# Four input transfers in place of eleven, two small steps moved to GpSimd, and other counts of zero matmuls in a gated cross-attention layer

## The chip, the cores and the metric

The kernel runs on one Trainium2 chip, on all 8 NeuronCores. Each core computes one of the eight batch elements and holds its own copy of all weights; the cores exchange nothing. The metric is the device time of the slowest core in microseconds. Most executions agree within 0.3%.

## What is computed

For each batch element `x` is 128 tokens (the "width") by 256 columns, `ctx_2048` the same shape. Cut to what matters:

```python
# attention: 16 heads of 8 rows each; the 256 columns attend to each other
q = layernorm(x).reshape(16, 8, 256);  k = v = ctx_2048.reshape(16, 8, 256)
weight = softmax(einsum('bct,bcs->bts', q * s, k * s), axis=-1)   # s = 8 ** -0.25
x = x + tanh(g_xattn) * einsum('bts,bcs->bct', weight, v).reshape(128, 256)
# feed-forward: 8 experts of 176, the 2 best of the 2 best groups, and a shared one of 352
h = layernorm(x);  scores = softmax(h @ gate_weight.T)
x = x + tanh(g_ffn) * (sum over kept experts of w * (silu(h @ g.T) * (h @ u.T)) @ d.T
                       + (silu(h @ sg.T) * (h @ su.T)) @ sd.T)
```

All of it is float32. Where the kernel uses TensorE's one-pass float32r form it splits a number into a rounded high part and a low part, so that the sum of a few products has the accuracy wanted.

## The kernel before

It is written without a scheduler: each engine has one hand-written list of instructions, and semaphores tie the lists together. An engine runs its list strictly in order, so an instruction that waits holds all that stand behind it.

**Layout of the attention.** The 16 heads are four groups of four; a head has 32 partitions (`ROW`), three copies of its 8 rows and two rows that carry the negated maximum in a high and a low part. `qs` and `ks` are the stacked queries and keys of a group: the first copy is the rounded value, another copy what the rounding left. A group is made by ScalarE or GpSimd in three steps: normalise (`q`, queries alone), scale and round (`qn`, `kn`), add (`qs`, `ks`). Group 0 is normalised with statistics taken from its own stacked rows `x0` (L507 to L519), so that the first scores can start early. The other groups use the statistics of the tokens `xtok` (L516 to L527), which GpSimd spreads over the rows (L299) and TensorE puts into place by a matmul with a selection matrix (`spread_statistics`, L781); ScalarE copies the result into `rows_rm` (L405).

**Pairs.** The scores are worked through in eight pairs of heads, p = 0 to 7. For each pair TensorE computes the scores (`scores(p)`, L706), VectorE reduces them to negated maxima and splits these (`maxima(p)`, L533), TensorE adds the maxima to the queries (`shift_queries(p)`, L736, with the rounded identity `identr`; `shift_maxima(p)`, L753), ScalarE copies the shifted queries out (`shifted_queries(p)`, L416), TensorE computes the scores less their maximum, transposed (`shifted_scores(p)`, L718), ScalarE takes the exponentials (`exponentials(p)`, L420), and TensorE multiplies by the values (`values`, L765). At the end the attention is turned, divided by the sums, and x1 is centred (`centre`, L564) for the feed-forward, whose first matmuls (L890) wait for it.

**GpSimd's list.** After the small statistics it makes the keys and queries of groups 1 to 3 (L304 to L318), the values (L335), the centred input (L344), then splits the weights (L349, L353), with the residuals of the attention (L360) in between.

**Zero matmuls.** `busy(n)` issues n matmuls of 256 columns on a tile of zeros (L685); their results are not used. `FILL_SHIFT[p]` adds as many to `shift_queries(p)`. TensorE's list starts so (L815 to L833), the count in brackets: busy(17), wait for x0's statistics, busy(4), wait for x0's reciprocal deviation, busy(4), wait for the normalised queries, busy(3), wait for their rounded copy, busy(3), scores(0), busy(3), spread_statistics, scores(1), busy(6), input_mean, shift_queries(0), shift_maxima(0), busy(4), shifted_scores(0).

**Transfers.** Before the weights eleven transfers are issued, nine by SyncE (L269 to L277) and two by ScalarE (L392, L393): the rows of group 0 (`x0`, `y0`), the tokens, the constants (identity, selection matrix, masks), rows 1 of x and of y, the other rows, the two gates, and the transposed y and x. Five weight blocks (L279) and the down weights (L280) follow on SyncE.

## Time and profile before

| | us |
|---|---|
| median of 3 runs (lowest, highest) | 51.74 (51.70, 52.01) |
| the profiled execution | 51.66 |
| its span, slowest core (all cores) | 49.8 (48.7 to 49.8) |
| TensorE matmul busy on the page's core | 44.6 |
| GpSimd busy | 35.7 |
| VectorE busy | 31.3 |
| ScalarE busy | 28.1 |

The span runs from a core's first to its last instruction; 1.86 us of the execution lie around it. The rows further down come from core 7, the slowest, unless another core is named. In them PE is TensorE's matmuls and PEld its weight loads, DVE is VectorE, ACT ScalarE and POOL GpSimd; L691 is line 691 of the kernel. Tiles of one prefix share a name in the profile: `rounded` is the tile that holds qn, qs, qm, kn and ks, `x` in `x0st<-x` is x0, `ST` is ST2. TensorE's busy time contains the zero matmuls, and starts of neighbouring matmuls tell its pace better than the modelled durations.

### The profile page before, as it was taken

What the parts mean: (1) busy time and instruction counts of PE and PEld (TensorE: products, weight loads), DVE (VectorE), ACT (ScalarE), POOL (GpSimd) and SP (SyncE); (2) the same over time, 40 slices, a digit from 0 to 9 for tenths busy, and PEclk for the clock granted to TensorE, in tenths of its full rate; (3) what the DMA queues carried; (4) which work ended last, traced back from release to release, by engine and by line L of the source; (5) the groups of instructions that cost most, each with busy time, mean ns of one, the idle gap of its engine ahead of it and who ended that gap; (6) DMA issues with size and microseconds to landing.
All of it is one profiled execution on the core that took longest, in us unless ns stands there. A gap on an engine that the chain in (4) does not pass through costs nothing.

```text
span 49.7 us, 979 instructions; the slowest of 8 cores (48.7 to 49.8 us)
## 1 busy us (share of the span) xinstructions
PE 44.6 (90%) x335; PEld 35.4 (71%) x335; DVE 31.3 (63%) x96; ACT 28.1 (56%) x52; POOL 35.7 (72%) x45
## 2 busy tenths in 40 slices
PE   0999999999999999999998989999999999999600
PEld 0999997888777555554623756688998999998200
DVE  2408842995999969991341685389989994730300
ACT  0654630796967887697584459399397634213000
POOL 5201468058998999999999999999999999900000
PEclk9999999999999999999999999999999999999999
DMA  0299698999999999997982000000000000000020
GB/s 0 26 298 275 156 182 255 362 309 298 327 308 366 325 337 349 338 300 219 288 288 105 0 7 0 0 0 0 0 0 0 0 7 0 0 0 0 0 86 20
DMA packets 2596, 7.25 MB, mean 146 GB/s; under 512 B 416, under 2 KB 1568, under 8 KB 2464
## 3 DMA queue, kind: packets, MB, share of 16 engines
q1 hardware_dynamic: 2304, 6.94, 46.6%
q10 hardware_dynamic: 288, 0.26, 1.6%
q8 instruction: 2, 0.03, 0.3%
q14 instruction: 2, 0.02, 0.1%
HBM read 7.07 MB, written 0.13 MB: 145 GB/s over the span
## 4 chain that ended last, share of the span: by engine, by line
PE 51%; POOL 32%; issue 5%; DVE 3%; ACT 3%; POOLq 0%; DVEq 0%; ACTq 0%
PE ST L687 14%; POOL wgu_lo L353 13%; POOL wgu_hi L349 7%; PE S L890 5%; PE S L898 4%; PE S L900 4%; PE S L899 4%; POOL rounded L318 3%; PE MR L934 3%; PE MR L929 3%; PE MR L928 3%; PE MR L930 3%; PE ST L914 3%; POOL q L308 2%; POOL rounded L304 2%
## 5 line engine op out<-in xcount | busy, mean ns | idle before, releaser
L353 POOL TENSOR_TENSOR wgu_lo<-wgu,wgu_hi 128x512 fp32r<-128x512 f32 (+2 forms) x8 | 13.4, 1694 | 0.2
L535 DVE TENSOR_REDUCE S<-S 128x4 f32<-128x1024 f32 x8 | 9.8, 1225 | 1.7 <-PE S L691 1.7
L687 PE MATMUL ST<-idle 128*128 128x256 f32 x44 | 8.9, 374 | 1.2 <-DVE idle L501 1.2
L687 PEld LDWEIGHTS ST<-idle 128*128 128x128 f32 x44 | 8.1, 279 | 1.4 <-DVE idle L501 1.2
L422 ACT ACTIVATE probs<-ST 128x1024 f32<-128x1024 f32 x7 | 7.2, 1025 | 1.5 <-PE ST L696 1.3
L366 POOL TENSOR_TENSOR rounded<-wd,wd_hi 128x512 fp32r<-128x512 f32 (+2 forms) x4 | 6.7, 1717 | 0.0
L696 PE MATMUL ST<-rounded 32*128 32x256 f32 x32 | 4.0, 325 | 0.3
L898 PE MATMUL S<-wgu_hi,cT_hi 128*128 128x256 f32 (+1 forms) x12 | 4.1, 343 | 0.0
L762 PE MATMUL AV<-probs,vt 128*32 128x256 f32 x48 | 3.8, 390 | 0.1
L691 PE MATMUL S<-rounded 32*128 32x256 f32 x32 | 3.9, 321 | 0.0
L318 POOL TENSOR_TENSOR rounded<-q,rounded 128x256 fp32r<-128x256 f32 x3 | 2.2, 731 | 2.3 <-ACT rounded L411 2.0
L900 PE MATMUL S<-wgu_hi,cT_lo 128*128 128x256 f32 (+1 forms) x12 | 3.8, 313 | 0.0
L899 PE MATMUL S<-wgu_lo,cT_hi 128*128 128x256 f32 (+1 forms) x12 | 3.7, 312 | 0.0
L349 POOL CAST wgu_hi<-wgu 128x960 fp32r<-128x960 f32 (+2 forms) x4 | 3.5, 864 | 0.0
L928 PE MATMUL MR<-wd_hi,rounded 128*128 128x256 f32 x11 | 3.4, 312 | 0.0
L696 PEld LDWEIGHTS ST<-rounded 32*128 32x128 f32 x32 | 2.5, 183 | 1.2 <-issue 0.7
L458 ACT ACTIVATE wd_hi<-wd 128x512 fp32r<-128x512 f32 (+2 forms) x4 | 3.1, 785 | 0.0
L929 PE MATMUL MR<-rounded 128*128 128x256 f32 x11 | 3.1, 281 | 0.0
L930 PE MATMUL MR<-wd_hi,hT_lo 128*128 128x256 f32 x11 | 3.1, 280 | 0.0
L294 POOL TENSOR_TENSOR x0rs<-x0ve,mhalf 128x1 f32<-128x1 f32 x1 | 0.6, 649 | 3.2 <-DVE x0ve L511 3.2
L890 PE MATMUL S<-wgu,cT 128*128 128x360 f32 (+1 forms) x8 | 2.6, 472 | 0.2 <-DVE cT L569 0.2
L475 ACT ACTIVATE probs<-S,fhalf 128x256 f32<-128x256 f32 (+2 forms) x4 | 2.2, 540 | 1.1 <-PE S L900 1.1
(147 smaller groups left out, 103.1 us busy)
## 6 DMA issues: line engine op xcount, KB each, us to landing
wd<-wd_dram SPq DMA_DIRECT2D x1, 1792.0 KB, 20.0
wgu<-wgu_dram SPq DMA_DIRECT2D x2, 512.0 KB, 13.9
wgu<-wgu_dram SPq DMA_DIRECT2D x1, 960.0 KB, 10.6
wgu<-wgu_dram SPq DMA_DIRECT2D x1, 832.0 KB, 12.3
wgu<-wgu_dram SPq DMA_DIRECT2D x1, 712.0 KB, 8.3
ys<-ys_dram SPq DMA_DIRECT2D x1, 256.0 KB, 5.5
xs<-xs_dram SPq DMA_DIRECT2D x1, 256.0 KB, 6.6
cst<-consts_dram SPq DMA_DIRECT2D x1, 170.0 KB, 4.6
```

The lines of the kernel that those rows point to most:

```text
L349: pool.tensor_copy(wgu_hi[:, split_columns(j, up)], wgu[:, part_columns(j, up)]).then_inc(wgu_high, 1)
L353: pool.tensor_tensor(wgu_lo[:, dst], wgu[:, part_columns(j, up)], wgu_hi[:, dst].bitcast(F32), ALU.subtract).then_inc(wgu_split, 1)
L366: pool.tensor_tensor(wd_lo[:, c, :], wd[:, c, :], wd_hi[:, c, :].bitcast(F32), ALU.subtract).then_inc(wd_split, 1)
L422: act.activation(probs[:, 2 * p:2 * p + 2, :, :].rearrange("p h c t -> p (h c t)"), whole(ST2), ACT.Exp).then_inc(exp_done, 1)
L535: dve.tensor_reduce(maxima_of(p), S[p % 2][:, :, :].rearrange("p h (c s) -> p (h c) s", s=L), AX.X, ALU.max, negate=True).then_inc(s_max, 1)
L687: pe.matmul(ST2[:, 0, 0:256], idle[:, 0:128], idle[:, :], start=True, stop=True)
L696: return pe.matmul(ST2[:, n, L * c:L * c + L], ks[r, p // 2, 128 * c:128 * c + 128], qm[r, p // 2, :], start=True, stop=True)
L890: mm = pe.matmul(bank, cT[:, c, :], w[:, c, :], start=(c == 0), stop=(c == TC - 1))
L898: pe.matmul(bank, cT_hi[:, c, :], high[:, c, :], start=(c == 0), stop=False)
L899: pe.matmul(bank, cT_hi[:, c, :], low[:, c, :], start=False, stop=False)
L900: mm = pe.matmul(bank, cT_lo[:, c, :], high[:, c, :], start=False, stop=(c == TC - 1))
L928: pe.matmul(y_bank, hT_hi[:, c, :], wd_hi[:, c, :], start=(c == 0), stop=False)
```

## The change

- The eleven transfers ahead of the weights become four, all issued by SyncE: `x0`; `early` (tokens, the two constant blocks that the row statistics need, the gates, y0: 647 columns a row); `pair` (rows 1 of x and y, identity and masks: 720 columns); `rest` (the other rows of x and y and both transposed inputs: 1536 columns). The bytes are the same but for a few; the host packs them.
- GpSimd adds the first keys (`ks[:, 0]`) and computes w's shift, both before on VectorE. VectorE aggregates the token statistics ahead of normalising q0.
- On ScalarE the gates' tanh moves forward, the keys of group 1 go behind qn0, the rounded identity behind qn1, and the copy of the input mean ahead of shifted_queries(0), the keys of group 2 behind it.
- The input mean has another bank, and shift_queries(2) instead of (1) waits for its copy.
- TensorE's list starts with busy(15), wait for x0's reciprocal deviation, busy(3), wait for the normalised queries, busy(3), wait for their rounded copy, busy(3), scores(0), busy(2), spread_statistics, scores(1), busy(5), input_mean, busy(5), shift_queries(0), busy(1), shift_maxima(0). `FILL_SHIFT` goes from (0, 2, 3, 2, 1, 0, 0, 0) to (0, 3, 3, 3, 2, 1, 0, 0).

```diff
--- before.py
+++ after.py
@@ -32,9 +32,12 @@
 M_HI, M_LO = 24, 25
 VCOL = 32
 
-C_ID, C_SEL, C_L4, C_L8, C_OWN = 0, 128, 256, 272, 336
-C_ALL = 340
-FILL_SHIFT = (0, 2, 3, 2, 1, 0, 0, 0)
+C_ID, C_L4, C_L8 = 0, 128, 144
+C_ALL = 208
+E_OWN, E_SEL, E_GATES = L, L + GROUPS, L + GROUPS + 128
+E_Y = E_GATES + 2
+E_ALL = E_Y + L + 1
+FILL_SHIFT = (0, 3, 3, 3, 2, 1, 0, 0)
 SHIFT_IN_AV = (0, 1, 3)
 
 
...
@@ -230,7 +240,7 @@
         tokens_of = (slice(0, 64), slice(64, 96), slice(96, 128))
         mean_tokens = (slice(0, 96), slice(96, 128))
         means = (S[1][:, 1, 0:96], AV[:, 0, 0:32])
-        input_means = AV[:, 1, W:2 * W]
+        input_means = MR[:, 1, 0:W]
         row_statistics = AV[:, 1, 0:2 * GROUPS]
         x1_bank = MR[:, 0, :]
         sc, gs_too, m8_too = MR[:, 0, 0:8], MR[:, 0, 8:12], MR[:, 0, 16:24]
@@ -267,14 +277,9 @@
         @block.sync
         def _(sp):
             sp.dma_start(x0[:, :], x0_dram).then_inc(x0_in, 16)
-            sp.dma_start(xtok[:, :], x).then_inc(x_in, 16)
-            sp.dma_start(cst[:, :], consts).then_inc(const_in, 16)
-            sp.dma_start(xs[:, 0, :], xs_dram[:, 0, :]).then_inc(x1_in, 16)
-            sp.dma_start(ys[:, 1:, :], ys_dram[:, 1:, :]).then_inc(ys_in, 16)
-            sp.dma_start(xs[:, 1:, :], xs_dram[:, 1:, :]).then_inc(xs_in, 16)
-            sp.dma_start(gates[:, :], gates_in_dram.partition_broadcast(128)).then_inc(gates_in, 16)
-            sp.dma_start(vtok[:, :, :], yT).then_inc(v_in, 16)
-            sp.dma_start(xTsb[:, :, :], xT).then_inc(xT_in, 16)
+            sp.dma_start(early[:, :], early_dram).then_inc(early_in, 16)
+            sp.dma_start(pair[:, :], pair_dram).then_inc(pair_in, 16)
+            sp.dma_start(rest[:, :], rest_dram).then_inc(rest_in, 16)
             for j in range(NB):
                 sp.dma_start(wgu[:, block_columns(j)], wgu_dram[:, block_columns(j)]).then_inc(w_in[j], 16)
             sp.dma_start(wd[:, :, :], wd_dram).then_inc(wd_in, 16)
@@ -292,20 +297,24 @@
             pool.wait_ge(mhalf_set, 1)
             pool.wait_ge(x0_ve, 1)
             pool.tensor_tensor(x0rs[:, :], x0ve[:, :], mhalf[:, :], ALU.pow).then_inc(x0_rstd, 1)
+            pool.wait_ge(early_in, 16)
+            pool.wait_ge(kn_done, 1)
+            pool.tensor_tensor(ks[:, 0, :], y0, kn[:, 0, :].bitcast(F32), ALU.add).then_inc(ks_ready[0], 1)
             pool.wait_ge(w_ve, 1)
             pool.tensor_tensor(wrm[:, 0:1], wve[:, :], mhalf[:, :], ALU.pow).then_inc(w_rstd, 1)
-            pool.wait_ge(const_in, 16)
+            pool.wait_ge(w_rstd, 1)
+            pool.tensor_scalar(wrm[:, 1:2], wrm[:, 0:1], wmv[:, 0:1], -1.0, ALU.mult, ALU.mult).then_inc(w_shift, 1)
+            pool.wait_ge(early_in, 16)
             pool.wait_ge(w_shift, 1)
             pool.tensor_tensor(wmr[:, :, :], wrm[:, :].unsqueeze(1).to_broadcast([W, GROUPS, 2]),
-                               cst[:, C_OWN:C_OWN + GROUPS].unsqueeze(2).to_broadcast([W, GROUPS, 2]),
-                               ALU.mult).then_inc(w_spread, 1)
+                               own_rows.unsqueeze(2).to_broadcast([W, GROUPS, 2]), ALU.mult).then_inc(w_spread, 1)
 
             def stacked_keys(g):
-                pool.tensor_tensor(ks[:, g, :], ys[:, g - 1, :], kn[:, g, :].bitcast(F32), ALU.add).then_inc(ks_ready[g], 1)
+                pool.tensor_tensor(ks[:, g, :], y_rows(g), kn[:, g, :].bitcast(F32), ALU.add).then_inc(ks_ready[g], 1)
 
             def normalised_queries(g):
                 pool.wait_ge(rows_done, 1)
-                pool.tensor_scalar(q[:, g, :], xs[:, g - 1, :], rows_rm[:, g, 0:1], rows_rm[:, g, 1:2],
+                pool.tensor_scalar(q[:, g, :], x_rows(g), rows_rm[:, g, 0:1], rows_rm[:, g, 1:2],
                                    ALU.mult, ALU.add).then_inc(q_done, 1)
 
             def scaled_queries(g):
@@ -317,20 +326,19 @@
                 pool.wait_ge(qn_done, g)
                 pool.tensor_tensor(qs[:, g, :], q[:, g, :], qn[:, g, :].bitcast(F32), ALU.add).then_inc(qs_ready[g], 1)
 
+            pool.wait_ge(pair_in, 16)
+            pool.wait_ge(kn_done, 2)
+            stacked_keys(1)
+            pool.wait_ge(pair_in, 16)
             pool.tensor_scalar(wdiag[:, :], ident, wmv[:, 0:1], float(L), ALU.mult, ALU.mult).then_inc(w_diag, 1)
-            pool.wait_ge(y1_in, 16)
-            pool.wait_ge(kn_done, 2)
-            pool.wait_ge(qs_ready[0], 1)
-            stacked_keys(1)
             stacked_queries(1)
-            pool.wait_ge(xs_in, 16)
+            pool.wait_ge(rest_in, 16)
             normalised_queries(2)
             scaled_queries(2)
             stacked_queries(2)
-            pool.wait_ge(ys_in, 16)
             pool.wait_ge(kn_done, 3)
             stacked_keys(2)
-            pool.wait_ge(v_in, 16)
+            pool.wait_ge(rest_in, 16)
             pool.wait_ge(gates_done, 1)
             pool.tensor_scalar(vt[:, :, :, 0:CH], vtok[:, :, :].rearrange("p c (h d) -> p c h d", d=CH),
                                tg[:, 0:1], 1.0, ALU.mult, ALU.mult).then_inc(vt_set, 1)
...
@@ -389,29 +396,27 @@
 
         @block.scalar
         def _(act):
-            act.dma_start(y0[:, :], y0_dram).then_inc(y0_in, 16)
-            act.dma_start(ys[:, 0, :], ys_dram[:, 0, :]).then_inc(y1_in, 16)
             act.wait_ge(zero_set, 1)
             act.activation(warm[:, :], zero[:, :], ACT.Exp)
-            act.wait_ge(y0_in, 16)
-            act.activation(kn[:, 0, :], y0[:, 0:L], ACT.Copy, scale=sgk).then_inc(kn_done, 1)
-            act.wait_ge(y1_in, 16)
-            act.activation(kn[:, 1, :], ys[:, 0, :], ACT.Copy, scale=sgk).then_inc(kn_done, 1)
+            act.wait_ge(early_in, 16)
+            act.activation(kn[:, 0, :], y0, ACT.Copy, scale=sgk).then_inc(kn_done, 1)
+            act.activation(tg[:, :], gates, ACT.Tanh).then_inc(gates_done, 1)
             act.wait_ge(q0_done, 1)
             act.activation(qn[:, 0, :], q[:, 0, :], ACT.Copy, scale=sgq).then_inc(qn0_done, 1)
-            act.wait_ge(const_in, 16)
-            act.activation(identr[:, :], ident, ACT.Copy).then_inc(identr_set, 1)
+            act.wait_ge(pair_in, 16)
+            act.activation(kn[:, 1, :], y_rows(1), ACT.Copy, scale=sgk).then_inc(kn_done, 1)
             act.wait_ge(rows_mm, 1)
             act.activation(rows_rm[:, :, :].rearrange("p g n -> p (g n)"), row_statistics, ACT.Copy).then_inc(rows_done, 1)
-            act.wait_ge(x1_in, 16)
             act.wait_ge(rows_done, 1)
-            act.activation(q[:, 1, :], xs[:, 0, :], ACT.Identity, scale=rows_rm[:, 1, 0:1],
+            act.activation(q[:, 1, :], x_rows(1), ACT.Identity, scale=rows_rm[:, 1, 0:1],
                            bias=rows_rm[:, 1, 1:2]).then_inc(q_done, 1)
             act.wait_ge(q_done, 1)
             act.activation(qn[:, 1, :], q[:, 1, :], ACT.Copy, scale=sgq).then_inc(qn_done, 1)
+            act.wait_ge(pair_in, 16)
+            act.activation(identr[:, :], ident, ACT.Copy).then_inc(identr_set, 1)
 
             def scaled_keys(g):
-                act.activation(kn[:, g, :], ys[:, g - 1, :], ACT.Copy, scale=sgk).then_inc(kn_done, 1)
+                act.activation(kn[:, g, :], y_rows(g), ACT.Copy, scale=sgk).then_inc(kn_done, 1)
 
             def shifted_queries(p):
                 act.wait_ge(m_t, p + 1)
@@ -426,15 +431,13 @@
                 act.wait_ge(st_mm, p + 1)
                 act.activation(probs[:, 2 * p:2 * p + 2, c, :], ST2[:, :, L * c:L * c + L], ACT.Exp).then_inc(exp_done, 1)
 
-            act.wait_ge(ys_in, 16)
-            scaled_keys(2)
-            shifted_queries(0)
             act.wait_ge(xmean_mm, 1)
             act.activation(xmean[:, :], input_means, ACT.Copy).then_inc(xmean_sb, 1)
+            shifted_queries(0)
+            act.wait_ge(rest_in, 16)
+            scaled_keys(2)
             exponentials(0)
             shifted_queries(1)
-            act.wait_ge(gates_in, 16)
-            act.activation(tg[:, :], gates[:, :], ACT.Tanh).then_inc(gates_done, 1)
             scaled_keys(3)
             exponentials(1)
             shifted_queries(2)
@@ -509,22 +512,18 @@
             dve.bn_aggr(x0mv[:, :], x0st[:, :]).then_inc(x0_mv, 1)
             dve.wait_ge(x0_mv, 1)
             dve.tensor_scalar(x0ve[:, :], x0mv[:, 1:2], EPS, float(CH), ALU.add, ALU.mult).then_inc(x0_ve, 1)
-            dve.wait_ge(y0_in, 16)
-            dve.wait_ge(kn_done, 1)
-            dve.tensor_tensor(ks[:, 0, :], y0[:, 0:L], kn[:, 0, :].bitcast(F32), ALU.add).then_inc(ks_ready[0], 1)
-            dve.wait_ge(x_in, 16)
-            dve.bn_stats(wst[:, :], xtok[:, :]).then_inc(w_bn, 1)
+            dve.wait_ge(early_in, 16)
+            dve.bn_stats(wst[:, :], xtok).then_inc(w_bn, 1)
+            dve.wait_ge(w_bn, 1)
+            dve.bn_aggr(wmv[:, :], wst[:, :]).then_inc(w_mv, 1)
             dve.wait_ge(x0_rstd, 1)
             dve.tensor_scalar(q[:, 0, :], x0[:, 0:L], x0mv[:, 0:1], x0rs[:, 0:1],
                               ALU.subtract, ALU.mult).then_inc(q0_done, 1)
-            dve.wait_ge(w_bn, 1)
-            dve.bn_aggr(wmv[:, :], wst[:, :]).then_inc(w_mv, 1)
             dve.wait_ge(w_mv, 1)
             dve.tensor_scalar(wve[:, :], wmv[:, 1:2], EPS, float(CH), ALU.add, ALU.mult).then_inc(w_ve, 1)
             dve.wait_ge(qn0_done, 1)
+            dve.wait_ge(q0_done, 1)
             dve.tensor_tensor(qs[:, 0, :], q[:, 0, :], qn[:, 0, :].bitcast(F32), ALU.add).then_inc(qs_ready[0], 1)
-            dve.wait_ge(w_rstd, 1)
-            dve.tensor_scalar(wrm[:, 1:2], wrm[:, 0:1], wmv[:, 0:1], -1.0, ALU.mult, ALU.mult).then_inc(w_shift, 1)
 
             def attention_copy(g):
                 dve.wait_ge(av_mm, g + 1)
...
@@ -739,6 +738,7 @@
                     pe.wait_ge(rows_done, 1)
                 elif p == 1:
                     pe.wait_ge(m_done, 1)
+                elif p == 2:
                     pe.wait_ge(xmean_sb, 1)
                 elif p == 3:
                     pe.wait_ge(m_done, 2)
...
@@ -809,26 +809,25 @@
             def input_mean():
                 pe.wait_ge(mean_set, 1)
                 pe.wait_ge(w_diag, 1)
-                pe.wait_ge(rows_done, 1)
                 pe.matmul(input_means, mean_of[:, :], wdiag[:, :], start=True, stop=True).then_inc(xmean_mm, 1)
 
             pe.wait_ge(idle_set, 1)
-            busy(17)
-            pe.wait_ge(x0_bn, 1)
-            busy(4)
+            busy(15)
             pe.wait_ge(x0_rstd, 1)
-            busy(4)
+            busy(3)
             pe.wait_ge(q0_done, 1)
             busy(3)
             pe.wait_ge(qn0_done, 1)
             busy(3)
             scores(0)
-            busy(3)
+            busy(2)
             spread_statistics()
             scores(1)
-            busy(6)
+            busy(5)
             input_mean()
+            busy(5)
             shift_queries(0)
+            busy(1)
             shift_maxima(0)
             busy(4)
             shifted_scores(0)
...
-            "y0_dram": np.ascontiguousarray(np.concatenate([yr[:, 0], sgk], axis=1)),
-            "xs_dram": np.ascontiguousarray(xr[:, 1:]),
-            "ys_dram": np.ascontiguousarray(yr[:, 1:]),
-            "x_dram": np.ascontiguousarray(xb),
-            "xT_dram": np.ascontiguousarray(xb.T.reshape(TC, 128, W).transpose(1, 0, 2)),
-            "yT_dram": np.ascontiguousarray(yb.T.reshape(TC, 128, W).transpose(1, 0, 2)),
+            "early_dram": np.ascontiguousarray(np.concatenate([xb, row_constants(), gates, yr[:, 0], sgk], axis=1)),
+            "pair_dram": np.ascontiguousarray(np.concatenate([xr[:, 1], yr[:, 1], constants()], axis=1)),
+            "rest_dram": np.ascontiguousarray(np.concatenate(
+                [xr[:, 2:].reshape(128, -1), yr[:, 2:].reshape(128, -1), yT, xT], axis=1)),
             **shared,
         })
     nc = bacc.Bacc("TRN2", target_bir_lowering=False, num_devices=1)
```

## Rows read from the trace of the kernel before

**Rows 1.** Cores: us from the first to the last instruction, mean granted TensorE clock
```profile
core 5: 48.7 us, clock 0.999
...
core 7: 49.8 us, clock 1.000
```

**Rows 2.** Chain that ended last, core 7: start us, us, what
```profile
1.18 6.68 PE ST L687 x31
...
9.91 0.52 ACT rounded L411
...
10.56 0.73 POOL rounded L318
```

**Rows 3.** Timeline, core 7, head: start us, us, engine, line, operation [idle before]
```profile
3.65 0.43 DVE L507 BATCH_NORM_STATS2 x0st<-x 128x6 f32<-128x256 f32 x1 [1.81 <-DMA x<-x_dram]
...
4.63 0.69 POOL L294 TENSOR_TENSOR x0rs<-x0ve,mhalf 128x1 f32<-128x1 f32 x1 [3.06 <-DVE x0ve L511]
...
5.36 0.41 DVE L518 TENSOR_SCALAR q<-x,x0mv,x0rs 128x256 f32<-128x256 f32 x1
...
6.35 0.43 DVE L525 TENSOR_TENSOR rounded<-q,rounded 128x256 fp32r<-128x256 f32 x1 [0.30 <-ACT rounded L401]
...
7.59 0.72 POOL L304 TENSOR_TENSOR rounded<-ys,rounded 128x256 fp32r<-128x256 f32 x1
...
7.79 0.50 PE L691 MATMUL S<-rounded 32*128 32x256 f32 x4
...
8.22 0.62 PE L687 MATMUL ST<-idle 128*128 128x256 f32 x3
```

**Rows 4.** Windows, 4 to 5 us, core 7, then core 5: stretch, us, busy (x)
```profile
4.00:5.00 1.00, 1.00 (x7) 1.00 (x7) 0.83 (x4) 0.37 (x1) 0.36 (x1) 1.00 1.03 162
4.00:5.00 1.00, 1.00 (x9) 1.00 (x9) 0.85 (x3) 0.36 (x2) 0.77 (x1) 1.00 0.98 214
```

**Rows 5.** Timeline, core 5: head, first shifted scores, first mean
```profile
4.57 0.42 DVE L516 BATCH_NORM_STATS2 wst<-xtok 128x6 f32<-128x256 f32 x1
...
6.67 0.50 PE L691 MATMUL S<-rounded 32*128 32x256 f32 x4
...
10.16 0.50 PE L696 MATMUL ST<-rounded 32*128 32x256 f32 x4
...
26.59 0.69 PE L806 MATMUL S<-aT,mean_of 128*128 128x96 f32 x4
```

**Rows 6.** Timeline, core 7, end of attention
```profile
28.05 0.60 POOL L360 TENSOR_TENSOR x1T<-aT,x0T 128x64 f32<-128x64 f32 x2
...
28.28 0.63 PE L806 MATMUL AV<-aT,mean_of 128*128 128x32 f32 x4
```

**Rows 7.** Timeline, core 2: first scores, first shifted scores, first mean
```profile
6.69 0.50 PE L691 MATMUL S<-rounded 32*128 32x256 f32 x4
...
10.42 0.51 PE L696 MATMUL ST<-rounded 32*128 32x256 f32 x4 [0.20 <-ACT rounded L418]
...
26.86 0.69 PE L806 MATMUL S<-aT,mean_of 128*128 128x96 f32 x4
```

**Rows 8.** Timeline, core 0: the token statistics
```profile
5.83 0.43 DVE L516 BATCH_NORM_STATS2 wst<-xtok 128x6 f32<-128x256 f32 x1 [0.84 <-DMA xtok<-x_dram]
```

**Rows 9.** Timeline, core 7, shifts of pairs 0 and 1 (PEld: weight loads)
```profile
6.53 0.31 ACT L403 ACTIVATE identr<-cst 128x128 fp32r<-128x128 f32 x1 [0.22 <-DMA cst<-consts_dram]
...
10.27 0.36 PE L749 MATMUL AV<-rounded,identr 128*128 128x256 f32 x1
...
10.36 0.31 PEld L756 LDWEIGHTS AV<-identr,mxs 128*128 128x128 f32 x2
...
10.84 0.38 ACT L418 ACTIVATE rounded<-AV 64x256 fp32r<-64x256 f32 x1
...
11.41 0.17 DVE L543 TENSOR_TENSOR mxs<-S,mxs 128x4 fp32r<-128x4 f32 x1
...
12.29 0.31 PEld L756 LDWEIGHTS AV<-identr,mxs 128*128 128x128 f32 x2
```

## What the change will do

> **What bounds the kernel now.** I read the cores first: they lie between 48.7 and 49.8 us, and the time of a run is that of the slowest, so what counts is the worst core, not the mean [rows 1]. The chain of waits comes next. On core 7 it begins with 31 zero matmuls in one piece, 6.68 us, and only then the first scores; from there it goes over the row statistics and ScalarE to GpSimd's first sum of queries [rows 2]. So the question for the head of the kernel is whether the data or the zero matmuls are late. The timeline answers it: VectorE has finished the stacked queries of group 0 at 6.35 + 0.43 = 6.78 us, and the scores that use them start at 7.79 [rows 3]. TensorE is a full microsecond late, and the fill is why: 6.68 / 31 = 0.215 us for 256 columns, against (8.22 - 7.79) / 4 = 0.108 us just behind it [rows 2, 3]. These are the two levels of the clock, 1.2 and 2.4 GHz. Core 5 has nine matmuls in the microsecond from 4 us where core 7 has seven [rows 4]: it reached the higher level sooner, and its first scores start at 6.67 [rows 5].
>
> The rest is a constant: 49.8 - 7.79 = 42.0 us on core 7 and 48.7 - 6.67 = 42.0 us on core 5 [rows 1, 3, 5]. The time is therefore "start of the first scores on the worst core, plus 42.0".
>
> What sets the 42.0? Two lines of work run side by side to the centring of x1: GpSimd, which ends its last residual at 28.05 + 0.60 = 28.65, and TensorE with ScalarE, whose last mean begins at 28.28 and ends at 28.91 [rows 6]. They are 0.26 us apart, so TensorE's line is the later by a little. Core 2 tests what a delay in it does. Its first scores start at 6.69, as on core 5, but ScalarE hands over the first shifted queries late and the first shifted scores begin at 10.42 instead of 10.16; 16 us later the mean is at 26.86 instead of 26.59 [rows 5, 7]. A delay of 0.26 us was still 0.27 us. There is no slack in TensorE's line; every 0.1 us put into it behind the first scores is paid.
>
> **The change, part by part.**
>
> *Zero matmuls ahead of the first scores: 31 become 24.* At 0.215 us each that is up to 7 x 0.215 = 1.5 us [rows 2], but the data now bind. Removing the first keys and rows 1 of the keys from ScalarE's queue leaves x0 alone on the engines; it may start VectorE some 0.3 us sooner than 3.65 [rows 3]. Against it, VectorE now aggregates the token statistics before it normalises q0, so q0 needs the transfer `early`, which carries 331 KB where xtok carried 131 KB. Bounds for its arrival: no better than 4.57, xtok's statistics on core 5 [rows 5]; as bad as 5.83, where core 0 waited 0.84 us for xtok [rows 8]. Ahead of it and in it lie 463 KB, against 525 KB in x0, y0, xtok and the first ys before, so I take no worse than before and for the worst of eight cores 5.1. From there: two statistics instructions 0.65 (bn_stats is 0.43 [rows 8]; the two and one small instruction took 4.63 - 3.65 = 0.98 [rows 3]), q0 0.41, then the six zero matmuls behind q0's wait, 6 x 0.215 = 1.29 at the lower level. First scores at 5.1 + 0.65 + 0.45 + 1.29 = 7.5; by the data alone 5.1 + 0.65 + (6.35 - 5.36) + 0.43 + 0.15 = 7.3 [rows 3]. I take 7.4: a gain of 0.4 us, between 0 (early at 5.5) and 1.0 (early at 4.6).
>
> *First keys' sum and w's shift on GpSimd.* The sum costs 0.72 there and 0.43 on VectorE [rows 3]. It starts when ScalarE's scaled keys are done, `early` + 0.55, and ends at `early` + 1.3, ahead of the stacked queries at `early` + 2.1: hidden, with 0.8 us to spare. The shift is a few hundred nanoseconds of GpSimd in place of 0.2 and two hand-overs; the statistics are spread only after the first scores, so it is hidden too. One zero matmul fewer ahead of the spread brings GpSimd's line 0.11 us forward. It is the earlier line already, so this earns nothing.
>
> *The rounded identity behind qn1.* Before, ScalarE copies it at 6.53, while nothing else is asked of it [rows 9]. Now it stands behind q1 and qn1: qn1 ends at 9.91 + 0.52 [rows 2], less the 0.11 and 0.1 by which the copy's start overlaps that end, the copy takes 0.31, and shift_queries(0) can start at about 10.57 where it started at 10.27. One more zero matmul stands between it and shift_maxima(0), 0.11. Together shift_maxima(0) moves from 10.36 to 10.79: +0.43 us [rows 9]. The five zero matmuls ahead of it (0.54 us) and the input mean fill just this wait, so they add little; the extra copy of the mean ahead of shifted_queries(0) ends in the same wait. ScalarE's copy of the shifted queries follows at once (10.84 before), and core 2 showed that they are on the path.
>
> *FILL_SHIFT.* Pairs 1, 3, 4 and 5 get one more zero matmul. For pair 1 the maxima are ready at 11.41 + 0.17 = 11.58 and TensorE turns them only at 12.29, when it is through with its fill [rows 9]: TensorE is late, not VectorE. Pairs 3 and 4 read the same in the timeline. For pair 5 ScalarE's exponential hides it. Three times 0.11 = +0.33 us; bounds 0 and 0.44.
>
> *Later transfers.* `pair` and `rest` carry what seven transfers did. `pair` is needed for the keys and queries of group 1, which ScalarE and GpSimd finish at 9.9 and 10.6 [rows 2], and lands, by the bytes, where cst and the first xs did. The weights move earlier if anything, and GpSimd comes to them only behind all keys and queries. Only core 2 lost time there (its 0.27), and it was not the worst core. Nothing, with a loss of some tenths if `rest` came after the shifted scores of pair 0.
>
> *Sum.* -0.4 + 0.43 + 0.33 = +0.4; a core whose clock rises as late as 7.4 us runs part of its first scores at the lower level, +0.1. The profiled execution took 51.66 us, 1.86 around the span of 49.8; its time becomes 51.66 + 0.5 = 52.2, and against the median of 51.74, 52.3 us.
>
> **The rivals.**
> *A late clock* (0.20). Fifteen fills end at 1.18 + 15 x 0.215 = 4.4, and x0's rstd is there at 4.63 + 0.69 = 5.32, with x0 sooner at 5.0 [rows 3]. TensorE then stands idle for 0.6 to 0.9 us in a stretch in which before it was busy on every core until the level rose. If the rise is put off on one core of eight to about 10 us, half of the 2 to 3.5 us behind the first scores is paid again: +1.0 to +1.75. Time 53.4 us. Against it: nothing in the trace shows what a pause ahead of the rise does, so it could be harmless.
> The Trainium skill (TensorE: Matmul & The Clock Gate, "What's actually happening") has the clock held at half by default and released by sustained activity; by that rule the pause delays the rise, by the sum above it costs nothing. The trace agrees as far as it goes: on cores 5 and 7 the rate doubled only after an unbroken run of matmuls.
> *The head wins and the fills are hidden* (0.26): faster. If `early` comes by 4.6 on all cores, the first scores start at 6.9 to 7.0 everywhere, and if VectorE's maxima rather than TensorE pace the pairs, the later fills cost nothing and some of the 0.43 is absorbed: -0.8 + 0.1, 51.0 us. It decides for faster once what is added behind the first scores is under 0.3 us. For it: VectorE's reductions run back to back in the middle. Against it: core 2.
> *A straggling `early`* (0.10). At 5.83 it puts the first scores at 8.1, and +0.3 + 0.76 gives 52.8 us.
> *The two cancel* (0.08): 51.7.
> The forecast itself has 0.36.
>
> **How the numbers follow.** The forecast's own range is 51.9 to 52.7. The range 51.0 to 53.4 takes in the fast rival's centre and the late clock's, and leaves out less than 2 in 10. What this kernel's measurement can tell from no change is 1%, 0.5 us. Faster by over 1% is nearly all of the fast rival: 0.25. Within 1%: two fifths of the forecast, the cancelling case, a little of the fast one: 0.27. Slower: the rest of the forecast, the clock and the straggler: 0.48.
>
> **What would show it.** In the profile after: first scores near 7.4 us on the worst core; the distance from there to the end 42.8 instead of 42.0; idle TensorE between 4.4 and 5.1; shift_queries(0) right behind ScalarE's identity copy; shift_maxima of pairs 1, 3 and 4 each later by 0.11 than the pair before it explains. I am wrong if 42.0 stays or shrinks, if the first scores start under 7.0 on all cores, or if a core still has 0.215 us per 256 columns beyond 8 us.

## The result and the profile after

The changed kernel is slower: 1.069 times the time of before, with an interval of 1.064 to 1.074. The ratio is taken over the two shorter of its four executions, 55.1 and 55.5 us, against a median of 51.7; the other two took 63.6 and 65.8 us, and they belong to the result, as will be seen. Of all executions of the kernel before, those that ran beside the experiments included, one took 53.95 us, with a lower clock on all four cores of one die; the others lie between 51.3 and 52.1 us. The profile shown here is of the one of 63.6 us, so its slowest core says how bad it gets, not what is usual.

The cores of the profile after (us from first to last instruction, mean granted clock) answer to [rows 1]:

```profile
core 0: 52.9 us, clock 1.000
...
core 2: 49.8 us, clock 1.000
...
core 5: 61.7 us, clock 0.751
```

Core 2 takes what cores took before. Core 0 is 3 us longer than the slowest core of before, and core 5 is 12 us longer. No instruction that the diff adds is anywhere near 12 us long. The mean clock of core 5 has the reason in it, 0.751.

The windows of core 5, with the granted clock as the third number from the end (the columns are those of [rows 4]):

```profile
5.00:8.00 3.00, 1.87 (x13) 1.32 (x12) 1.40 (x6) 1.62 (x4) 1.82 (x5) 1.00 0.97 281
8.00:20.00 12.00, 12.00 (x58) 10.39 (x59) 6.16 (x12) 5.25 (x11) 8.74 (x14) 0.50 0.99 320
20.00:38.00 18.00, 18.00 (x121) 10.47 (x123) 7.89 (x17) 8.59 (x14) 9.15 (x7) 0.50 0.30 101
39.00:50.00 11.00, 10.70 (x60) 8.66 (x57) 8.12 (x37) 7.79 (x15) 9.77 (x10) 1.00 0.00 1
```

From 8 to 38 us TensorE is, by the profile, busy without a break and has half its clock. From 39 us on it has all of it again. (Ahead of the first change of level the column prints 1.00 whatever the pace is, and so does the mean clock of a core; there only the distance of the starts tells the level.) On core 0 the same lower level lasts from the start to 13.7 us, although its mean clock reads 1.000. Which core is hit, and for how long, differs from one execution to the next.

What TensorE did ahead of the fall is in the timeline of core 5's head, to be read beside [rows 3]:

```profile
1.18 3.98 PE L686 MATMUL ST<-idle 128*128 128x256 f32 x18 [1.18 <-DVE idle L504]
...
2.84 0.43 DVE L510 BATCH_NORM_STATS2 x0st<-x 128x6 f32<-128x256 f32 x1 [1.00 <-DMA x<-x_dram]
...
3.82 0.56 POOL L299 TENSOR_TENSOR x0rs<-x0ve,mhalf 128x1 f32<-128x1 f32 x1 [2.24 <-DVE x0ve L514]
...
5.29 0.43 DVE L516 BATCH_NORM_STATS2 wst<-early 128x6 f32<-128x256 f32 x1 [1.62 <-DMA early<-early_dram]
...
5.85 0.38 DVE L520 TENSOR_SCALAR q<-x,x0mv,x0rs 128x256 f32<-128x256 f32 x1
...
6.28 1.17 PE L686 MATMUL ST<-idle 128*128 128x256 f32 x6 [1.13 <-DVE q L520]
...
7.38 0.50 PE L690 MATMUL S<-rounded 32*128 32x256 f32 x4
```

x0's statistics begin at 2.84, and its reciprocal deviation is there at 4.4, against 3.65 and 5.32 on core 7 before [rows 3]: x0 did come sooner (over the eight cores at 2.84 to 3.44, before at 3.25 to 3.88). `early` is the problem. VectorE has nothing to do for 1.62 us and takes the token statistics up at 5.29; q0, which needs none of `early`, stands behind them in VectorE's list and begins at 5.85. TensorE has used up 18 zero matmuls by 5.2 and stands idle until q0 is ready at 6.28. Its clock had risen at 4.7; at 8.1 it is taken back. On cores 0, 1 and 3 the pause came ahead of the rise, and there the clock rose only near 13.7 us. Core 3, with the zero matmuls behind q0 and the first scores at the lower level:

```profile
6.89 1.65 PE L686 MATMUL ST<-idle 128*128 128x256 f32 x6 [1.08 <-DVE q L520]
...
8.47 0.79 PE L690 MATMUL S<-rounded 32*128 32x256 f32 x4
```

On the eight cores `early` is taken up between 4.37 us (core 2) and 5.99 us (core 6), and the first scores start between 6.46 and 8.49 us, where before they started between 6.67 and 7.79.

Core 2, whose clock held, shows what the change costs without the clock ([rows 5] and [rows 7] are its like of before):

```profile
6.46 0.50 PE L690 MATMUL S<-rounded 32*128 32x256 f32 x4
...
7.44 0.51 ACT L407 ACTIVATE rounded<-pair,early 128x256 fp32r<-128x256 f32 x1 [1.58 <-DMA pair<-pair_dram]
...
9.32 0.46 PE L812 MATMUL MR<-wdiag,mean_of 128*128 128x128 f32 x2 [0.56 <-POOL wdiag L333]
...
11.26 0.50 PE L695 MATMUL ST<-rounded 32*128 32x256 f32 x4
...
28.05 0.69 PE L806 MATMUL S<-aT,mean_of 128*128 128x96 f32 x4
```

From the first scores to the first mean of x1's centring it is 28.05 - 6.46 = 21.59 us, against 19.92 on core 5 before [rows 5]. There is one new wait in it: `pair` landed late, so the keys of group 1 were scaled only at 7.44, GpSimd's list moved with them, and TensorE waited for the diagonal that GpSimd makes behind the keys (the input mean, at 9.32). The row counts 0.56 us of idle time from the modelled end of the matmul before; by the starts, five zero matmuls from 7.90 at 0.108 us each, it is 0.88 us. The other 0.8 us are the longer list.

### The profile page after: what moved, and what is told of

Its sections match the earlier page's. It is cut to its first block, busy times and chain, and to the rows that moved or that the text cites. A ratio compares the mean times of both kernels' runs of the same rounds, so it can differ in the third digit from the quotient of the medians.

```text
span 61.7 us, 971 instructions; the slowest of 8 cores (49.8 to 61.7 us)
## 1 busy us (share of the span) xinstructions
PE 56.4 (91%) x336; PEld 43.1 (70%) x336; DVE 31.0 (50%) x94; ACT 28.2 (46%) x52; POOL 36.7 (59%) x47
## 4 chain that ended last, share of the span: by engine, by line
PE 84%; DMA 7%; DVE 3%; issue 1%; ACT 1%; SPq 1%
PE AV L762 10%; PE ST L695 9%; PE ST L686 9%; DMA early<-early_dram 7%; PE S L690 5%; PE S L889 4%; PE MR L749 4%; PE MR L756 3%; PE S L899 3%; PE S L898 3%; PE S L897 3%; PE MR L762 3%; PE S L800 2%; PE MR L933 2%; PE MR L928 2%; PE MR L927 2%
## 5 line engine op out<-in xcount | busy, mean ns | idle before, releaser
L686 PE MATMUL ST<-idle 128*128 128x256 f32 x41 | 10.2, 406 | 2.3 <-DVE idle L504 1.2
L367 POOL TENSOR_TENSOR x1T<-aT,x0T 128x64 f32<-128x64 f32 (+1 forms) x3 | 1.1, 364 | 10.9 <-DVE aT L559 10.9
L762 PE MATMUL AV<-probs,vt 128*32 128x256 f32 x48 | 6.5, 634 | 0.0
L695 PE MATMUL ST<-rounded 32*128 32x256 f32 x32 | 6.4, 494 | 0.0
L690 PE MATMUL S<-rounded 32*128 32x256 f32 x32 | 5.9, 462 | 0.0
L695 PEld LDWEIGHTS ST<-rounded 32*128 32x128 f32 x32 | 4.0, 306 | 1.4 <-issue 0.8
L690 PEld LDWEIGHTS S<-rounded 32*128 32x128 f32 x32 | 3.8, 293 | 0.4
L530 DVE COPY avsb<-AV 128x256 f32<-128x256 f32 x3 | 1.3, 425 | 5.4 <-PE AV L762 5.4
L749 PEld LDWEIGHTS MR<-rounded,identr 128*128 128x128 f32 x5 | 1.4, 288 | 3.5 <-issue 3.5
L423 ACT ACTIVATE rounded<-MR 64x256 fp32r<-64x256 f32 x5 | 1.9, 376 | 3.9 <-PE MR L756 3.9
```

Of the source, the lines that this page charges most:

```text
L686: pe.matmul(ST2[:, 0, 0:256], idle[:, 0:128], idle[:, :], start=True, stop=True)
L690: return pe.matmul(S[p % 2][:, n, L * c:L * c + L], qs[r, p // 2, 128 * c:128 * c + 128], ks[r, p // 2, :], start=True, stop=True)
L695: return pe.matmul(ST2[:, n, L * c:L * c + L], ks[r, p // 2, 128 * c:128 * c + 128], qm[r, p // 2, :], start=True, stop=True)
L762: return pe.matmul(av_bank(h // IN_GROUP)[32 * i:32 * i + 32, :], vt[:, c, h, :], probs[:, h, c, :], start=(c == 0), stop=(c == TC - 1))
```

## The experiments

Thirteen further kernels were run. The theories: A, idle TensorE in the head costs the clock. B, the loss lies behind the first scores, in the added zero matmuls and the late identity. C, the transfers themselves are late.

**The head's zero matmuls put back into the changed kernel.**

```diff
-            busy(15)
+            busy(17)
+            pe.wait_ge(x0_bn, 1)
+            busy(4)
             pe.wait_ge(x0_rstd, 1)
-            busy(3)
+            busy(4)
             pe.wait_ge(q0_done, 1)
```

> The changed kernel with the 31 zero matmuls of the head put back where they stood (17, 4, 4, 3, 3), all else as changed. Theory A, the idle TensorE of the head costs the clock: the pauses shrink but don't go, since the waits for q0 and qn0 still stand behind `early` (up to 6.3 to 6.9 us, while 25 matmuls at 0.215 us end at 6.6): fewer cores at the lower level behind 8 us, 52 to 53.5 us. Theory B, the zero matmuls and the identity copy behind the first scores are the loss: nothing gained, 55 us. Theory C, the late transfer alone: the first scores stay at 7.4 to 8.5, 54 to 55 us.

Measured: median 52.96 us (52.27 to 53.05), 1.020 (1.013 to 1.028) against before. In the profiled execution all clocks rose by 7.2 us and stayed up. Seven zero matmuls more are worth over 2 us at the least (52.96 against 55.1), and none of the four executions is above 60 us. A stands, and some 1.1 us against the kernel before are left over.

**The changed head alone, in the kernel before.**

```diff
-            busy(17)
-            pe.wait_ge(x0_bn, 1)
-            busy(4)
+            busy(15)
             pe.wait_ge(x0_rstd, 1)
-            busy(4)
+            busy(3)
             pe.wait_ge(q0_done, 1)
```

> The kernel before with the changed head of TensorE's list only (15, 3, 3, 3 instead of 17, 4, 4, 3, 3). Theory A: pauses of 0.6 to 1 us ahead of x0's reciprocal deviation, so on some cores the clock rises late or falls back, 53 to 56 us. Theories B and C: the clock doesn't care, first scores 0.5 us sooner, 51.2 us.

Measured: 54.95, 62.67, 63.22, 63.49 and 63.92 us. With the old transfers, orders and everything else, the seven missing zero matmuls bring the whole loss back, also the executions above 60 us. The cores of the shortest execution, and then TensorE on its core 0:

```profile
core 0: 52.4 us, clock 1.000
...
core 5: 48.8 us, clock 1.000
...
core 6: 52.5 us, clock 1.000
```

```profile
1.18 3.57 PE L687 MATMUL ST<-idle 128*128 128x256 f32 x15 [1.18 <-DVE idle L501]
...
5.09 1.01 PE L687 MATMUL ST<-idle 128*128 128x256 f32 x3 [0.35 <-POOL x0rs L294]
...
6.42 1.73 PE L687 MATMUL ST<-idle 128*128 128x256 f32 x6 [0.31 <-DVE q L518]
...
8.07 0.79 PE L691 MATMUL S<-rounded 32*128 32x256 f32 x4
8.79 0.58 PE L687 MATMUL ST<-idle 128*128 128x256 f32 x1
```

Fifteen zero matmuls end at 4.4, the next three start at 5.09, the six behind q0 at 6.42, all at about 0.215 us each. The scores take 8.79 - 8.07 = 0.72 us from their first start to the fill behind, where a core with its clock up needs 0.43. On this core the clock rose only at 13.5 us (its mean of 1.000 is the print of a core that had not yet risen, as above). B and C cannot give this.

**Pause or number?** The same 31 zero matmuls, but with the pause made on purpose and the rest behind it.

```diff
-            busy(17)
-            pe.wait_ge(x0_bn, 1)
-            busy(4)
+            busy(14)
             pe.wait_ge(x0_rstd, 1)
-            busy(4)
+            busy(11)
```

> The kernel before with the same 31 zero matmuls in the head, but 14 ahead of x0's reciprocal deviation and 11 behind it, so that TensorE pauses 1 us at 4.2 and then has more than enough to do. Theory A1, the pause is what costs the clock: cores that rise late or fall back, 54 us or more. Theory A2, it is the number of matmuls ahead of the first scores that counts and the pause is harmless: the list is only later, first scores at 8.9 at the lower level, 52.7 us, and all clocks up by 7.5 us.

Measured: 53.6, 53.8, 54.0 and 63.7 us, ratio 1.042 (1.035 to 1.048). The timeline of core 3, below it two rows of core 2, and one each of cores 1 and 4:

```profile
1.17 3.36 PE L687 MATMUL ST<-idle 128*128 128x256 f32 x14 [1.17 <-DVE idle L501]
...
5.67 4.00 PE L687 MATMUL ST<-idle 128*128 128x256 f32 x17 [1.14 <-POOL x0rs L294]
...
9.60 0.65 PE L691 MATMUL S<-rounded 32*128 32x256 f32 x4
...
5.06 2.40 PE L687 MATMUL ST<-idle 128*128 128x256 f32 x17 [0.53 <-POOL x0rs L294]
...
7.38 0.50 PE L691 MATMUL S<-rounded 32*128 32x256 f32 x4
...
5.07 3.97 PE L687 MATMUL ST<-idle 128*128 128x256 f32 x17 [0.54 <-POOL x0rs L294]
...
5.95 2.29 PE L687 MATMUL ST<-idle 128*128 128x256 f32 x17 [1.42 <-POOL x0rs L294]
```

On core 3 TensorE stands still from 4.2 to 5.67 us, and the 17 zero matmuls behind take 3.9 us, 0.23 each: the lower level, until nearly 10 us. On core 2 the pause was 4.2 to 5.06, and the same 17 take 2.3 us: there the clock rose at 5.1 all the same. So a pause costs the clock though the count is the same. Its length does not say how much: core 1 paused as long as core 2 (0.54 and 0.53 us by the rows) and rose only at 8.9, while core 4, with the longest pause of all, 1.42 us, had its clock up when it went on (17 zero matmuls in 2.3 us by its row). What makes one core lose and another not is left open here. Nor is it shown that the count plays no part: 24 zero matmuls gave over 62 us in four of five executions, 31 with this pause in one of four, but the 24 also leave a second pause behind q0's wait.

**How few will do?** 28 zero matmuls in the kernel before, the three taken from behind the waits (17, 4, 3, 2, 2).

```diff
             pe.wait_ge(x0_rstd, 1)
-            busy(4)
+            busy(3)
             pe.wait_ge(q0_done, 1)
-            busy(3)
+            busy(2)
             pe.wait_ge(qn0_done, 1)
-            busy(3)
+            busy(2)
```

> The kernel before with 28 instead of 31 zero matmuls in the head, the three taken behind the waits (17, 4, 3, 2, 2). Its pauses are the 0.3 to 0.5 us that cores 0 and 6 had before, a little longer. If such short pauses are harmless, the worst core's first scores come 0.4 to 0.6 us sooner, 51.3 us; if the loss sets in already here, some runs lie at 53 us and above.

Measured: median 51.50 us (51.23 to 51.76, ten executions), ratio 0.997 (0.994 to 1.000). No execution lost its clock. Core 3, the slowest of that profile at 49.4 us:

```profile
1.17 6.22 PE L687 MATMUL ST<-idle 128*128 128x256 f32 x28 [1.17 <-DVE idle L501]
...
7.33 0.50 PE L691 MATMUL S<-rounded 32*128 32x256 f32 x4
```

The first scores start at 7.33 where the worst core had 7.79. 0.2 us of these 0.46 are seen in the time, and the interval just reaches 1.

**q0 and its rounded copy ahead of the waits for `early`**, in the changed kernel with its 24 zero matmuls.

```diff
-            dve.wait_ge(early_in, 16)
-            dve.bn_stats(wst[:, :], xtok).then_inc(w_bn, 1)
-            dve.wait_ge(w_bn, 1)
-            dve.bn_aggr(wmv[:, :], wst[:, :]).then_inc(w_mv, 1)
             dve.wait_ge(x0_rstd, 1)
             dve.tensor_scalar(q[:, 0, :], ...).then_inc(q0_done, 1)
+            dve.wait_ge(early_in, 16)
+            dve.bn_stats(wst[:, :], xtok).then_inc(w_bn, 1)
+            dve.wait_ge(w_bn, 1)
+            dve.bn_aggr(wmv[:, :], wst[:, :]).then_inc(w_mv, 1)
```

(On ScalarE the wait for q0 and qn0 likewise go ahead of the wait for `early`.)

> The changed kernel with q0 on VectorE and its rounded copy on ScalarE moved ahead of the waits for `early`; fills as changed. Theory A: TensorE gets its zero matmuls from 5 us on and pauses only 0.4 to 0.6 us at 4.4, and again until the first keys' sum: most of the loss goes, 51.8 to 53.5 us, but not all. Theory B: 55 us, unchanged. Theory C: unchanged too, as the keys still wait for `early`.

Measured: 54.96, 55.06, 55.26 and 65.42 us: nothing won. TensorE on core 5:

```profile
5.15 1.62 PE L686 MATMUL ST<-idle 128*128 128x256 f32 x9 [0.42 <-POOL x0rs L299]
...
7.49 0.50 PE L690 MATMUL S<-rounded 32*128 32x256 f32 x4 [0.72 <-POOL rounded L302]
...
9.21 0.79 PE L690 MATMUL S<-rounded 32*128 32x256 f32 x4
```

The later pause has moved. q0 and qn0 no longer hold anything, so the nine zero matmuls run through and end at 6.8; then the first scores wait 0.72 us for GpSimd's sum of the first keys, which stands behind `early`. On this core the clock had risen at 4.6 and was taken back at 8.0. My expectation that most of the loss would go was wrong: I had freed two of the three things that wait for `early`.

**The later zero matmuls alone, in the kernel before.**

```diff
-FILL_SHIFT = (0, 2, 3, 2, 1, 0, 0, 0)
+FILL_SHIFT = (0, 3, 3, 3, 2, 1, 0, 0)
...
-            busy(3)
+            busy(2)
             spread_statistics()
             scores(1)
-            busy(6)
+            busy(5)
             input_mean()
+            busy(5)
             shift_queries(0)
+            busy(1)
             shift_maxima(0)
```

> The kernel before with the changed counts of zero matmuls behind the first scores only (2, 5, 5 and 1, and the new FILL_SHIFT). No pause is added, so theory A gives the price of the longer list alone: five ahead of shift_queries(0) 0.54, one 0.11, two fewer 0.22, three in FILL_SHIFT 0.33: +0.6 to +0.8 us, 52.4 us. Theory B, that these carry the loss of the changed kernel: 54 us or more.

Measured: median 52.59 us, ratio 1.021 (1.012 to 1.029), by the medians +0.76 us (52.59 against 51.83). TensorE on core 7 (first scores, first shifted scores, first mean):

```profile
7.72 0.50 PE L691 MATMUL S<-rounded 32*128 32x256 f32 x4
...
11.69 0.50 PE L696 MATMUL ST<-rounded 32*128 32x256 f32 x4
...
28.47 0.69 PE L806 MATMUL S<-aT,mean_of 128*128 128x96 f32 x4
```

From the first scores to the first shifted scores it is 3.97 us where core 5 had 10.16 - 6.67 = 3.49 [rows 5], so +0.48; to the mean 20.75 against 19.92, so the other +0.35 lie in FILL_SHIFT. The forecast had +0.43 (with the late identity, which is not in this run) and +0.33. B is real but small.

**All counts back, identity copied early.** Of the change there remain the four transfers, GpSimd's two steps and the order of the statistics.

```diff
             act.activation(kn[:, 1, :], y_rows(1), ACT.Copy, scale=sgk).then_inc(kn_done, 1)
+            act.activation(identr[:, :], ident, ACT.Copy).then_inc(identr_set, 1)
             act.wait_ge(rows_mm, 1)
...
-            act.wait_ge(pair_in, 16)
-            act.activation(identr[:, :], ident, ACT.Copy).then_inc(identr_set, 1)
```

(The counts of zero matmuls go back in TensorE's list and in `FILL_SHIFT`; that part is left out.)

> The changed kernel with all counts of zero matmuls as before (head, middle and FILL_SHIFT) and the rounded identity copied ahead of the row statistics; what is left of the change are the four transfers, the two steps on GpSimd and the order of the token statistics. The longer list cost 0.8 us on the kernel before, so it should be won back from the 52.9 us of the run with the head alone: 52.0 us. If the transfers and the orders cost nothing of their own, 51.7; if q0 behind `early` is what holds the first scores, 52.2 with first scores at 8.0 to 8.5 on the worst core.

Measured: median 51.54 us, 0.997 (0.993 to 1.000) over ten executions, and **the identity left late, counts back**:

> The changed kernel with all counts of zero matmuls as before, and the rounded identity left where the change puts it, behind qn1. Against the run with the identity copied early this prices the place of the identity alone. By the steps of the prediction shift_queries(0) waits until some 0.3 us later: 51.9 us; if that wait is hidden by what TensorE has to do, 51.5.

Measured: median 51.91 us, 1.004 (1.001 to 1.008). First scores, shift_queries(0) and first mean, with the identity early (core 5), then late (core 7):

```profile
7.83 0.50 PE L689 MATMUL S<-rounded 32*128 32x256 f32 x4
...
10.32 0.36 PE L748 MATMUL AV<-rounded,identr 128*128 128x256 f32 x1
...
27.77 0.69 PE L805 MATMUL S<-aT,mean_of 128*128 128x96 f32 x4
```

```profile
7.62 0.50 PE L690 MATMUL S<-rounded 32*128 32x256 f32 x4
...
10.44 0.39 PE L749 MATMUL AV<-rounded,identr 128*128 128x256 f32 x1
...
27.91 0.69 PE L806 MATMUL S<-aT,mean_of 128*128 128x96 f32 x4
```

Early, shift_queries(0) is 2.49 us behind the first scores and the mean 19.94; late, 2.82 and 20.29. The late identity is worth about 0.35 us, in the trace and in the time, and the delay of pair 0 once more arrives whole at the mean. But in the changed kernel the trace shows it free: the version above with the added zero matmuls alone has 3.97 us to the first shifted scores, and the changed kernel with its head put back has 3.99 (7.81 to 11.80 on its core 1). The five zero matmuls cover the late identity, or the identity covers them; only one of the two is paid. In the time the two kernels are 0.37 us apart all the same (52.96 against 52.59), and the profiled execution of the one with its head put back, 52.27, is its shortest; that difference stays open.

`pair` does cost something here, on single cores. On core 2 of the version with the identity early, ScalarE got the keys of group 1 only at 8.97:

```profile
8.97 0.51 ACT L407 ACTIVATE rounded<-pair,early 128x256 fp32r<-128x256 f32 x1 [1.94 <-DMA pair<-pair_dram]
```

Its mean of x1 came at 28.50 although its first scores started at 7.64, it was the slowest core with 50.2 us, and this execution took 52.12 where the median is 51.54. In the profiled execution with the identity late it was core 1 (8.72, 50.1 us).

**And q0 and qn0 ahead of `early` as well.**

> As the run before it, and q0 and its rounded copy ahead of the waits for `early`. The first scores then wait for the zero matmuls again (7.8 us) or for the first keys, `early` + 1.4. If the arrival of `early` is a cost of its own through q0, this one is 0.2 to 0.4 us faster, 51.7 us; if the keys bind as well, the same as without it.

Measured: median 51.65 us, 0.999 (0.997 to 1.002), no better than without it. With 31 zero matmuls q0 behind `early` costs nothing that can be measured.

**28 in the head of this version.**

> The version with counts and identity back, with three zero matmuls fewer in the head (17, 4, 3, 2, 2). Where the fills still set the first scores (cores that rise late) it wins up to 0.6 us; but q0 stands behind `early` here, so the pauses are longer than in the kernel before with 28. 51.3 us if the clock holds; single runs of 53 us and more if it does not.

Measured: ratio 0.994 (0.990 to 0.997) over its eight shortest executions, but the twelve reach from 51.2 to 58.6 us, three of them above 53, each with a lower clock on one core alone. The same 28 that held with the old transfers in ten executions did not always hold when q0 waits for `early`; ten and twelve executions are few to tell such rates apart.

**No zero matmuls in shift_queries**, `FILL_SHIFT` all zero, in the version with counts back:

> The version with counts and identity back, and no zero matmuls in shift_queries at all (8 fewer). If TensorE paces the pairs there, five of them (pairs 1, 3, 4 and two or three of pair 2) are worth 0.11 us each: 50.9 us. If the pauses that remain cost the clock, as in the head, 53 us and more. If VectorE's maxima pace the pairs, nothing: 51.5.

Measured: 56.9 to 58.4 us, six executions, and with 28 in the head besides,

> Both: 28 in the head and none in shift_queries. If both hold the clock, 50.7 us; this one tells whether the two add.

57.6 to 59.7 us in seven. One row of core 3 and the windows of core 5 of the first, and below them a window of core 5 of the version with the fill:

```profile
14.50 0.44 PE L755 MATMUL AV<-identr,mxs 128*128 128x128 f32 x2 [0.35 <-DVE mxs L541]
```

```profile
12.00:16.00 4.00, 3.47 (x33) 2.27 (x32) 3.86 (x7) 3.20 (x7) 3.73 (x7) 0.99 0.98 314
16.00:20.00 4.00, 4.00 (x29) 2.04 (x30) 2.16 (x7) 2.32 (x3) 3.92 (x4) 0.50 1.04 344
20.00:24.00 4.00, 4.00 (x30) 2.39 (x33) 3.06 (x7) 1.98 (x4) 3.92 (x4) 0.50 0.99 330
...
12.00:16.00 4.00, 4.00 (x35) 3.25 (x36) 3.75 (x7) 3.19 (x6) 3.61 (x7) 1.00 0.98 297
```

With its fill gone TensorE stands and waits for the maxima of pair 3 (the row shows 0.35 us), and between 15.3 and 17.5 us all eight cores had their clock taken back, for 7 to 17 us. (From 38.6 to 40.0 us on, six of the eight had 0.81 of the clock besides; core 0, which did not, still took 54.8 us.) Until then the fill had cost next to nothing: from the first shifted scores to those of pair 2 it is 4.37 us on core 0 without it (11.02 to 15.39) and was 4.45 on core 7 before (11.27 to 15.72), with seven zero matmuls more in between. My sum for it, 0.11 us for each of five, was wrong: it stood in gaps that were there anyway, and it held the clock. Only what is more than the gaps hold is paid, as in the run with one more each.

**One queue for the eleven transfers of before.** The two of ScalarE issued by SyncE, y0 second and the first ys fourth.

```diff
             sp.dma_start(x0[:, :], x0_dram).then_inc(x0_in, 16)
+            sp.dma_start(y0[:, :], y0_dram).then_inc(y0_in, 16)
             sp.dma_start(xtok[:, :], x).then_inc(x_in, 16)
+            sp.dma_start(ys[:, 0, :], ys_dram[:, 0, :]).then_inc(y1_in, 16)
...
-            act.dma_start(y0[:, :], y0_dram).then_inc(y0_in, 16)
-            act.dma_start(ys[:, 0, :], ys_dram[:, 0, :]).then_inc(y1_in, 16)
```

> The kernel before with its two transfers of ScalarE's queue issued by SyncE instead (y0 second, ys 0 fourth), all eleven on one queue, nothing else. It prices the one queue. Behind the output's transfer SyncE waited 0.5 us for the other engines in the kernel before and 0.2 us in the one with the four transfers. If that comes from ScalarE having issued transfers, the wait is 0.2 here too; if it comes from the smaller number of transfers or semaphores, 0.5. The first scores come later by the 0.4 us of each issue that now stands ahead of a later transfer, or not at all where the zero matmuls set them: 51.5 to 52.0 us.

Measured: median 51.99 us, 1.008 (1.004 to 1.012), with one execution of 57.3. The first ys are issued later, ScalarE scales the keys of group 1 ahead of qn0 and holds it, and the first scores come at 8.10 us on core 0. x0's statistics begin at 2.82 to 3.24 us here, as early as with the four transfers, so what brings x0 forward is that ScalarE no longer issues transfers beside it. What it was run for is the last wait of SyncE behind the output's transfer. This kernel's core 7, then core 2 of the changed kernel:

```profile
SPq L78 <- PEq L78: 0.5, 1, 0.5
```

```profile
SPq L81 <- PEq L81: 0.2, 1, 0.2
```

With one queue but eleven transfers it is still 0.5 us; with four it is 0.2. So these 0.3 us of the closing part come with the smaller number of transfers or of semaphores, not with ScalarE's queue. Which of the two was not tried. In the trace they are all that the version with all counts back gains: on its core 5 the output's transfer is issued at 47.40, on core 7 before at 47.36, and the spans are 49.5 and 49.8 us. In the time it gains 0.17 us (51.54 against 51.71).

## Why the prediction was wrong

I forecast 52.3 us in a range of 51.0 to 53.4. Slower was right, by the sign; the size was not (+3.4 us at the least where +0.5 was forecast), and neither was the likeliest cause.

- *Zero matmuls ahead of the first scores, -0.4 us.* This step failed. I priced fewer matmuls by the time they take, 0.215 us each, with x0's arrival as the other side, and let the clock be. The runs with the changed head alone (55 to 64 us) and with the pause alone (53.6 to 63.7 us) show that the edit costs 3 us at best and 11 to 12 us in four of five executions of the first, and that the pause it opens is by itself enough to cost about 2 us. Nor was there any gain on the worst core: its first scores started at 8.49 us and not at 7.4, as `early` was taken up at 5.92 there.
- *A late clock, 0.20 and +1.0 to +1.75 us.* The mechanism was there as a rival, with too small a chance and mis-sized twice over. I saw only a rise put off to about 10 us; measured were rises at 13.7 us, and above all a clock that had risen and was withdrawn at 8 us. The second was not in the prediction at all. And I counted only the stretch to pair 0 as paid again. Once at the lower level inside the attention, core 5 stayed there for 31 us. My reason against it, that nothing in the trace shows what a pause does, was a reason for a wider range and not for a smaller chance.
- The Trainium skill (TensorE: Matmul & The Clock Gate, "What's actually happening") has the clock released by activity and held back without it. The traces agree in direction: with the pause ahead of the rise the clock of cores 0, 1 and 3 rose only near 13.7 us, where all had risen by 7.4 us before. I had weighed that rule and let the sum go by the row that knew nothing of it. The pauses in front of the harm were 0.3 to 1.5 us long by the rows, some cores having two, and pauses of the same lengths did none on other cores.
- *`early` at 5.1 us on the worst core, at worst 5.83.* It came at 4.37 to 5.99 us, on three cores later than 5.83. The bytes were not the measure: the last rows of a transfer can straggle. By the packets' records of the trace, nine tenths of its 128 rows had landed on core 6 at 3.7 us and the last at 5.5; on core 2 it was 3.5 and 3.8. It also held more than I had seen: q0, qn0 behind the first keys, and the first keys' sum. I had followed it to q0 alone.
- *First keys' sum and w's shift on GpSimd, hidden.* Both were. The sum took 0.79 us; it is hidden as long as q0 is later, and became the last wait as soon as q0 was set free.
- *Identity +0.43 with the zero matmuls ahead of it nearly free; FILL_SHIFT +0.33.* Sum 0.76, measured +0.76 in the time and +0.83 in the trace, with the zero matmuls alone: right in size. The attribution was not: without the late identity the zero matmuls cost the same in the trace, and without the zero matmuls the identity costs 0.35. For FILL_SHIFT the size was right (+0.35).
- *Later transfers, nothing.* Wrong where `pair` was taken up at 7.4 us (core 2: TensorE waits for the diagonal). In the changed kernel that core did not set the time; in the version with all counts back such a core did (taken up at 8.97 on core 2, 52.12 us).
- *From the first scores to the end 42.8 instead of 42.0.* Measured 50.4 - 7.81 = 42.6 on a core that kept its clock in the version with the head put back; 0.3 us of it are won in the closing part, which I did not foresee.

## What to carry to other kernels

Zero matmuls in a gap are not free filling whose number may be set by the time they take: they hold the clock. Ask of each edit that makes TensorE's list shorter where it will stand idle instead, and count the price of the lower level for the rest of the stage, not for the gap. And when transfers are joined, list everything that waits for the joined one; an instruction in order behind such a wait is late as well, though it needs none of the data.

A kernel like this needs many executions to be judged. With 24 zero matmuls in the head it gave 55 us once and 63 to 64 us four times, and with 28 and q0 behind `early` 51.2 to 52.4 us in nine executions and 53.6, 55.1 and 58.6 in three.

## What was not expected of the hardware

- The clock of a core can be withdrawn again early on: on core 5 it rose at 4.7 us, and behind a pause of 1.13 us it was back at the lower level at 8 us; over the cores this lasted 3 to 31 us.
- The length of a pause does not decide: with 0.54 us core 1 of the pause run rose at 8.9 us, with 1.42 us core 4 lost nothing.
- At the lower level inside the attention TensorE was by the profile busy throughout (12.00 of 12 us and 18.00 of 18 us in the windows of core 5) and did not get its clock back until the last values of the attention, at 38.8 us. How that is decided stays open here.
- With four transfers in place of eleven, and fewer semaphores, the last wait behind the output is 0.2 us instead of 0.5.
